# A decoder layer on one core: VectorE's half of the split of x at the end of a head's work

## The diff under test

VectorE's `split_x` calls move from the start of the pass over head j to its end. The condition and the list of chunks are the same. ScalarE's `split_x`, which rounds the same chunk, stays at the start of its pass.

```diff
         def step(s, par, batch):
             for j in range(HG):
-                if isinstance(s, int) and s in SPLITS:
-                    for n in SPLITS[s][j]:
-                        split_x(n)
                 if has(s, -1 if j == 3 else -2):
...
                     pt_lo(h - 1, j, 2)
                 if j == 2 and has(s, 0):
                     qk_lo(s, par, K)
+                if isinstance(s, int) and s in SPLITS:
+                    for n in SPLITS[s][j]:
+                        split_x(n)
```

## The program it belongs to

```python
# x: (2, 512, 1024), ctx: (2, 1024, 1024), fp32
x = layernorm(x + self_attention(x))     # 32 heads of 32, ALiBi bias, causal mask, softmax
x = layernorm(x + cross_attention(x, ctx))   # one head: softmax(Q K^T / 32) @ ctx
x = layernorm(x + ffn(x))                # silu(x @ Wg^T) * (x @ Wu^T), then @ Wd^T; 3584 wide

# self_attention, per batch:
q, k, v = split(x @ w_qkv.T + b_qkv)     # 32 heads
scores = q @ k.T / sqrt(32) + alibi      # masked above the diagonal
out = softmax(scores) @ v
return out @ w_out.T + b_out
```

## Baseline

| what | number |
|---|---|
| time before, median of 3 runs | 1528.39 us (1528.31 to 1528.52) |
| profiled execution's own time | 1530.62 us |
| span of the profile | 1528.8 us |
| TensorE busy | 1511.6 us (99% of the span) |
| VectorE busy | 669.1 us (44%) |
| ScalarE busy | 665.4 us (44%) |
| GpSimd busy | 354.7 us (23%) |
| TensorE's share of the chain that ended last | 92% |
| granted clock of TensorE | 0.999 of full speed |

### One profiled run, no edit

How to read it: one execution, slowest core, us unless ns; L and a number is a source line. 1 busy time by engine, 2 the same in 40 slices (tenths; PEclk the granted TensorE clock), 3 DMA queues, 4 the chain that set the end, 5 groups by cost and what they waited for, 6 DMA issues and landing times.

```text
span 1528.8 us, 24323 instructions
## 1 busy us (share of the span) xinstructions
PE 1511.6 (99%) x8342; PEld 1103.6 (72%) x8342; DVE 669.1 (44%) x1435; ACT 665.4 (44%) x1373; POOL 354.7 (23%) x257
## 2 busy tenths in 40 slices
PE   8999999999999999999999999999999999999998
PEld 6778888888888888888888885544468844444786
DVE  4777777777774638722133564321210042121012
ACT  5677777777885333223235432311123322111332
POOL 6445455455672333444100000000000000000000
PEclk9999999999999999999999999999999999999999
DMA  8456455464673422232232321222212214222122
GB/s 260 138 132 172 112 149 162 113 162 136 163 204 125 165 83 96 83 124 96 83 97 85 88 90 56 83 79 72 82 56 75 90 56 150 70 82 83 49 75 96
DMA packets 68375, 167.12 MB, mean 109 GB/s; under 512 B 10064, under 2 KB 10832, under 8 KB 68304
## 3 DMA queue, kind: packets, MB, share of 16 engines
q1 hardware_dynamic: 67728, 165.13, 35.9%
q10 hardware_dynamic: 576, 1.05, 0.2%
HBM read 124.19 MB, written 8.39 MB: 87 GB/s over the span
## 4 chain that ended last, share of the span: by engine, by line
PE 92%; ACT 2%; DVE 2%; issue 2%; DMA 1%; POOL 0%; SPq 0%; DVEq 0%; POOLq 0%; ACTq 0%
PE bank L1722 25%; PE bank L646 16%; PE bank L1133 14%; PE bank L1766 12%; PE bank L1433 11%; PE bank L667 4%; PE bank L734 3%; PE bank L657 2%; ACT probs L448 1%; PE bank L1778 1%; DMA x_raw<-in_x_t 1%; PE bank L1451 0%; PE bank L699 0%; DVE pt_lo L534 0%; PE bank L712 0%
## 5 line engine op out<-in xcount | busy, mean ns | idle before, releaser
L1722 PE MATMUL bank<-x2t_hi,gu 128*128 128x512 f16 x896 | 339.6, 379 | 0.0
L1722 PE MATMUL bank<-x2t_lo,gu 128*128 128x512 f16 x896 | 339.6, 379 | 0.0
L646 PE MATMUL bank<-t_hi,w_hi 128*128 128x512 f32 x408 | 174.9, 429 | 1.2 <-POOL w_lo L296 1.2
L1722 PEld LDWEIGHTS bank<-x2t_hi,gu 128*128 128x128 f16 x896 | 87.7, 98 | 105.5 <-issue 0.5
L1722 PEld LDWEIGHTS bank<-x2t_lo,gu 128*128 128x128 f16 x896 | 87.7, 98 | 105.1
L1766 PE MATMUL bank<-wd,h_hi 128*128 128x512 f32 x416 | 162.2, 390 | 0.0
L1766 PE MATMUL bank<-wd,h_lo 128*128 128x512 f32 x416 | 161.9, 389 | 0.0
L296 POOL TENSOR_TENSOR w_lo<-w_raw,w_hi 128x1024 fp32r<-128x1024 f32 x52 | 124.5, 2395 | 158.3 <-ACT w_hi L355 158.3
L646 PE MATMUL bank<-t_lo,w_hi 128*128 128x512 f32 x408 | 161.0, 395 | 0.0
L646 PE MATMUL bank<-t_hi,w_lo 128*128 128x512 f32 x408 | 160.3, 393 | 0.0
L448 ACT ACTIVATE probs<-probs,neg_top 128x512 f32<-128x512 f32 (+3 forms) x256 | 141.1, 554 | 12.3 <-DVE neg_top L591 12.2
(11 more groups left out here) (157 smaller groups left out, 2578.5 us busy)
## 6 DMA issues: line engine op xcount, KB each, us to landing
stack<-qk SPq DMA_DIRECT2D x256, 128.0 KB, 2.4
gu<-in_gate_up SPq DMA_DIRECT2D x56, 512.0 KB, 3.5
w_raw<-in_wqkv SPq DMA_DIRECT2D x46, 512.0 KB, 5.3
dw_raw<-in_dense SPq DMA_DIRECT2D x42, 512.0 KB, 3.5
ctx_raw<-in_ctx SPq DMA_DIRECT2D x64, 256.0 KB, 2.6
wd_raw<-in_down SPq DMA_DIRECT2D x56, 256.0 KB, 2.6
att_t_scratch<-att_t SPq DMA_DIRECT2D x16, 256.0 KB, 5.5
resid<-in_x SPq DMA_DIRECT2D x2, 2048.0 KB, 10.8
```

Source lines behind the costliest of these rows:

```text
L646: last = nc.tensor.matmul(proj[(par + kind) % 2][:, :], w_half[a][:, kind, c, :], x_half[b][:, batch, c, :], start=(n % (3 * C) == 0), sto ...
L1722: last = nc.tensor.matmul(bank[:, :], gu[:, p, g, c, :], x2t_half[half][:, b, c, :], start=(c == 0 and half == HI), stop=(c == C - 1 and h ...
```

## Measured

New time over old: 0.9963, so close to no change.

The changed kernel takes 1522.95 us (median of 6 runs, 1522.16 to 1523.49) against 1528.43 us (1528.31 to 1528.98) for the kernel before: a ratio of 0.9963, 95% interval 0.995 to 0.9976, or 5.5 us less (3.7 to 7.6).

What follows compares the result with a forecast made beforehand. The prediction took TensorE to set the time where the change acts: 30.76 + 30.90 - 2 x 27.8 = 6.1 us saved, so 1528.4 - 6.1 = 1522.3 us, range 1521.2 to 1524.8.

Steps and rivals of the forecast that it cites:

- The cause: Steps 2 and 3: VectorE's split waits for ScalarE's rounded half before the score blocks; moved, its 2.57 us idle goes.
- The sum: Steps 2 and 3 fall from 30.76 and 30.90 us to about 27.8 us each, 6.1 us together.
- its work hardly larger: TensorE in steps 2 and 3: own work hardly above step 4's; four waits, 3.4 us in total, and further small gaps.
- Behind step 3: Everything behind the two steps is bound by TensorE and keeps its length.
- The splits in their new places: At head ends, splits of about 0.7 us nearly fit VectorE's 0.60 and 0.34 us idles, 0.1 and 0.35 us over.
- The small loss that was held possible: A split beside GpSimd's work might again take 1.56 us, not 0.69, costing some tenths of each step.
- The strongest way to no gain: ScalarE's unmoved half still delays transposed pieces; steps stay near 30.8 us, kernel 1528 us; within 0.2% had chance 0.05.

## Looking back

### Why the prediction was right

**The cause.** VectorE worked its list in order, and at the head of heads 1 and 2 of steps 2 and 3 that list had a split that needed ScalarE's rounded half, which ScalarE made only behind the exponentials of the head before. VectorE idled 2.57 us at each of the four splits, split for 0.7 to 1.6 us, and only then took up score blocks for which TensorE waited. With the split at the end of the pass the half was long there (finished 4.3 us earlier in the first place), and the four idles were gone: steps 2 and 3 fell from 30.76 and 30.90 us to 27.73 and 27.74 us, and the kernel from 1528.43 to 1522.95 us. That the split's place in VectorE's list costs so much only because its half comes late was shown by leaving VectorE as before and letting ScalarE round one pass earlier: 1522.95 us as well.

**The sum.** The forecast was 6.1 us, from the excess of the two steps over the next one, which has no splits; by the trace the two steps gave 6.19 us. Of that excess, 6.18 us, the profile before showed 4.23 us as TensorE idle and 1.95 us as TensorE busy, with the same number of its instructions (217 or 218 a step); the forecast called its work hardly larger, but went by the steps' lengths and so took in both, and both went. The measured medians differ by 5.5 us, with an interval of 3.7 to 7.6 us that holds it. The runs of the changed kernel lie between 1522.16 and 1523.49 us; what scatters by 1.3 us was not traced. Behind step 3 nothing was given back: 1408.9 us before, 1409.0 us after.

**The splits in their new places.** The forecast set each split, at 0.7 us, against VectorE's idle ahead of the next head's sum in the step without splits; it let them overrun by 0.1 and 0.35 us and put the steps at 27.8 us. The kernel before shows, in that step, when a head's `neg_top`, which ends its score blocks, comes and when the next head's sum begins:

```profile
128.58 0.17 DVE L591 TENSOR_SCALAR neg_top<-top 128x4 f32<-128x4 f32 x1
...
129.67 0.56 DVE L557 TENSOR_REDUCE o_sum<-bank 128x128 f32<-128x384 f32 x1 [0.60 <-PE bank L734]
...
134.39 0.17 DVE L591 TENSOR_SCALAR neg_top<-top 128x4 f32<-128x4 f32 x1
...
136.49 0.56 DVE L557 TENSOR_REDUCE o_sum<-bank 128x128 f32<-128x384 f32 x1 [0.34 <-PE bank L734]
```

That is 1.09 and 2.10 us. In step 2 of the changed kernel it is 66.42 - 64.86 = 1.56 us and 72.96 - 70.83 = 2.13 us. So the first split overran by about 0.5 us and not 0.1, since it took 1.22 us beside GpSimd and not 0.7; the second hardly overran at all. It cost nothing: TensorE was busy for 27.73 of 27.73 us and 27.74 of 27.74 us in the two steps. The small loss that was held possible, should a split be slow beside GpSimd again, did not come, although the splits were slow again in the first place. The two overruns were mis-sized, and the forecast step of 27.8 us held all the same, because a sum 0.5 us late did not yet make TensorE wait.

**The strongest way to no gain** was that ScalarE's unmoved half would go on delaying the transposed pieces of probabilities that VectorE works on. ScalarE kept the same 21.9 us of work in those steps, with its half in the same place, and the steps came down to the length of the one without splits all the same. Its half fits into ScalarE's spare time.

**What the prediction left unsaid** is how wait and work share the loss. With the wait alone put back at the head of the pass the two steps were 2.2 us longer by the trace; with the work alone there, and the half rounded early, 0.8 us; with both, as in the kernel before, 6.2 us. By the medians of the whole kernel it is 1.6, 0.0 and 5.5 us. Either way that is at least twice the sum of the parts. In the first place VectorE has 0.97 + 1.29 = 2.26 us to spare, and only what runs past that delays the score blocks: there the wait alone cost 0.2 us and wait and work together 1.7 us. In the second place it has no idle ahead of them, and the wait alone cost 1.1 us of the 1.7 us. With the second place alone put back, wait and work cost 2.8 us over both steps.

The Trainium skill's page "Perfetto Trace Analysis", section "Optimization Strategy", says to find the gaps of the engine that one optimizes for, look up what ends them, and let that dependency start sooner or finish faster. This case's trace agrees, but took two steps back: TensorE's gaps, 3.4 us in four, named VectorE's score blocks, and only VectorE's own gaps, 2.57 us each, named ScalarE's rounding.

### What to carry to other kernels

Work that nobody needs soon (here first read five or six steps later) should not stand at the head of an in-order engine's list when it waits for another engine's late result: everything behind it waits too. Either move it behind the urgent work or have its input made earlier; both gave 1522.95 us here. Price such a wait against the spare time at its place, not by its length, and price wait and work together: here about 2.2 and 0.8 us alone, 6.2 us in one row.

### What the runs showed of the hardware

The same split on VectorE took 0.68 us in the second new place and 1.22 us in the first. The changed kernel's timeline of the first, and GpSimd's beside it:

```profile
65.28 1.22 DVE L503 TENSOR_TENSOR t_lo<-x_raw,t_hi 128x512 fp32r<-128x512 f32 x1
```

```profile
64.91 1.04 POOL L304 TENSOR_TENSOR bias_tile<-consts 128x512 f32<-128x512 f32 x1 [2.35 <-DVE top L525]
66.03 0.78 POOL L308 TENSOR_TENSOR bias_tile<-bias_tile,consts 128x128 f32<-128x128 f32 x1
```

The split began at 65.28 us, while GpSimd's first instruction ran until 65.95 us, and ended at 66.50 us, 0.55 us behind that. GpSimd's second instruction began at 66.03 us, took 0.78 us where it took 0.46 or 0.47 us elsewhere in this step, and ended 0.31 us behind the split. In the kernel before, the split of 1.56 us overlapped the same GpSimd instruction for longer:

```profile
62.90 1.56 DVE L503 TENSOR_TENSOR t_lo<-x_raw,t_hi 128x512 fp32r<-128x512 f32 x1 [2.57 <-ACT t_hi L359]
```

```profile
62.88 1.04 POOL L304 TENSOR_TENSOR bias_tile<-consts 128x512 f32<-128x512 f32 x1
```

GpSimd's ended at 63.92 us and the split at 64.46 us, 0.54 us behind it. So the split ended equally long after GpSimd's instruction, whether the two had overlapped for 0.67 or for 1.02 us: they look taken in turn, not shared. The Trainium skill's page "SBUF — State Buffer", section "Summary: rules for kernel authors", says that when a VectorE instruction with two inputs in SBUF and a GpSimd instruction that reads SBUF run at once, the second one to issue fully blocks until the first is done. By that rule, the trace agrees in both directions; no run was made for it alone.
